# Flag products moved from between a chunk's scores and their copy to its first quarter of queries

### What does this kernel compute?

```python
kw = kT[src, :, etype]                  # one row per edge, gathered
m = vT[src, :, etype]
a = jnp.einsum('ehd,ehd->eh', kw, q[dst]) * pri[:, etype].T / SQRT_D
att = edge_softmax(a, dst, n)           # softmax over the edges of one destination
msg = (m * att[:, :, None]).reshape(-1, H * HS)
hag = jax.ops.segment_sum(msg, dst, num_segments=n)
```

### What does the change do?

For each chunk, the two small products that spread its flags into `turn_ps` are issued after the first quarter's keys have been used, ahead of the first quarter of the next chunk's queries. The wait for the flags' loads goes with them. The turn of the scores now raises `s_turn` by itself; the products come earlier in TensorE's order, so the semaphore still covers them.

```diff
                         for q in range(3):
                             pe.wait_ge(s_kq[b], i * 4 + q + 1)
+                            if q == 0:
+                                pe.wait_ge(s_flag[b], (i + 1) * 32)
+                                for d in range(2):
+                                    pe.matmul(turn_ps[:, 1 + d, :], spread[:], flag[:, b, d, :], start=True, stop=True)
                             spread_q(pe, slow, 1 - b, q, i + b)
                         pe.wait_ge(s_score[b], (i + 1) * 4)
-                        pe.transpose(turn_ps[:, 0, :], score[:], ident[:])
-                        pe.wait_ge(s_flag[b], (i + 1) * 32)
-                        for d in range(2):
-                            last = pe.matmul(turn_ps[:, 1 + d, :], spread[:], flag[:, b, d, :], start=True, stop=True)
-                        last.then_inc(s_turn[b], 1)
+                        pe.transpose(turn_ps[:, 0, :], score[:], ident[:]).then_inc(s_turn[b], 1)
                         spread_q(pe, slow, 1 - b, 3, i + b)
```

### What does the profiler show before the change?

The page is one execution under the profiler, slowest core; times in us unless marked ns, Lnnn a source line. Parts: engine busy times, 40 slices in busy tenths (PEclk is TensorE's granted clock), DMA queues, the critical chain, the costliest instruction groups (busy, mean ns, idle before and its releaser), DMA issues. The chain is left out here.

```text
span 5959.1 us, 75979 instructions
## 1 busy us (share of the span) xinstructions
PE 3884.6 (65%) x19279; PEld 2905.0 (49%) x19280; DVE 3573.7 (60%) x6758; ACT 1663.9 (28%) x4125; POOL 3940.2 (66%) x3960
## 2 busy tenths in 40 slices
PE   2888856666666666665388876666666666666424
PEld 1222345555555555554133335555556566555424
DVE  3554556666666666665566656666666666666557
ACT  0444511111111111111266651222222222222226
POOL 5556477777777777776133337777777777777565
PEclk8888866766766776676599997666666666766656
DMA  7999856666666666666289976666666666666511
GB/s 132 380 356 368 352 153 183 183 186 186 187 183 186 184 191 182 184 185 175 58 365 372 376 299 174 186 185 190 186 184 190 191 185 184 193 187 185 134 40 34
DMA packets 412467, 1226.67 MB, mean 206 GB/s; under 512 B 169539, under 2 KB 222791, under 8 KB 362018
## 3 DMA queue, kind: packets, MB, share of 16 engines
q0 software_dynamic: 202768, 852.28, 44.2%
q1 hardware_dynamic: 121302, 144.14, 12.0%
q10 hardware_dynamic: 88036, 226.86, 10.1%
HBM read 576.49 MB, written 718.81 MB: 217 GB/s over the span
## 5 line engine op out<-in xcount | busy, mean ns | idle before, releaser
L1138 POOL DMA_INDIRECT kv_e<-table_d,row_s x1568 | 1544.2, 985 | 489.6 <-issue 486.3
L1138 POOL DMA_INDIRECT kv_e_<-table_d,row_s_ x1568 | 1538.1, 981 | 485.1 <-issue 480.8
L1307 PE MATMUL sum_ps_<-pv_,to_rank_ 128*128 128x136 f32 x3136 | 630.4, 388 | 148.5 <-DVE pv_ L1225 148.5
L1307 PE MATMUL sum_ps<-pv,to_rank 128*128 128x136 f32 x3136 | 603.4, 376 | 148.3 <-DVE pv L1225 148.3
L1307 PEld LDWEIGHTS sum_ps_<-pv_,to_rank_ 128*128 128x128 f32 x3136 | 611.1, 292 | 176.8 <-issue 176.8
L1307 PEld LDWEIGHTS sum_ps<-pv,to_rank 128*128 128x128 f32 x3136 | 584.2, 280 | 176.6 <-issue 176.6
L1273 PE MATMUL qe_ps<-q_w,of_rank 128*128 (+1 forms) x3168 | 538.9, 328 | 154.1 <-DVE kq L1204 117.9
L1273 PE MATMUL qe_ps_<-q_w_,of_rank_ 128*128 (+1 forms) x3168 | 530.3, 326 | 119.3 <-DVE kq_ L1204 95.1
L1204 DVE TENSOR_TENSOR kq<-kv_e,qe_ps 128x512 f32<-128x512 f32 x392 | 268.2, 684 | 543.8 <-DMA kv_e<-table_d,row_s 543.5
L1204 DVE TENSOR_TENSOR kq_<-kv_e_,qe_ps_ 128x512 f32<-128x512 f32 x392 | 268.2, 684 | 510.3 <-DMA kv_e_<-table_d,row_s_ 510.1
L1273 PEld LDWEIGHTS qe_ps<-q_w,of_rank 128*128 128x128 f32 x3168 | 469.5, 230 | 214.4 <-issue 202.0
(11 more groups left out here) (401 smaller groups left out, 6487.8 us busy)
## 6 DMA issues: line engine op xcount, KB each, us to landing
part_d<-sums ACTq DMA_DIRECT2D x98, 1088.0 KB, 4.6
part_d<-sums_ ACTq DMA_DIRECT2D x98, 1088.0 KB, 4.8
local_b<-local_d SPq DMA_DIRECT2D x100, 512.0 KB
local_b_<-local_d SPq DMA_DIRECT2D x100, 512.0 KB
kv_e<-table_d,row_s POOLq DMA_INDIRECT x1568, 2.7
kv_e_<-table_d,row_s_ POOLq DMA_INDIRECT x1568, 2.8
q_w<-q_d SPq DMA_DIRECT2D x100, 64.0 KB
q_w_<-q_d SPq DMA_DIRECT2D x100, 64.0 KB
```

What stands on the lines that cost most here:

```text
L1138: pool.indirect_dma_start(out=kv_e[:, b, t, :], out_offset=None, in_=table_d, in_offset=bass.IndirectOffsetOnAxis(ap=row_s[:, b, t:t + 1], ...
L1307: last = pe.matmul(sum_ps[:, n % 3, (t - t0) * REC:(t - t0 + 1) * REC], to_rank[:, b, t, :], pv[:, b, t, :], start=True, stop=True)
```

### How fast was the old version?

| | |
|---|---|
| Median of 3 runs | 5966.14 us (5964.56 to 5966.78) |
| Profiled execution: time, span | 5960.97 us, 5959.1 us |
| GpSimd (POOL) busy | 3940.2 us, 66% |
| TensorE (PE) busy | 3884.6 us, 65% |
| VectorE (DVE) busy | 3573.7 us, 60% |
| ScalarE (ACT) busy | 1663.9 us, 28% |
| Granted TensorE clock, mean | 0.724 |

### Faster or slower?

About level: a run takes 0.39% more time than it did.

The changed kernel took 5989.48 us, median of ten runs (5975.38 to 5996.03), against 5965.35 us for the kernel before beside it (5951.33 to 5973.82): a ratio of 1.0039, 95% interval 1.0028 to 1.0049. It is slower by 24 us, where a gain of 2.4 us was forecast. The profiled execution took 5981.39 us, 20.4 us above that of before.

The account below looks back on a forecast made before the run. The prediction took GpSimd's gathers to bound the edge stage, at 20.7 us a chunk. Only the tails of the two layers were to shrink, by 2 x 1.2 = 2.4 us, giving 5963.5 us, range 5954 to 5972 us.

Parts of the forecast that it names:

- GpSimd sets the pace: Edge stage: GpSimd's gathers bound it; GpSimd waited for VectorE's messages only 1.8 us in 2000 us.
- What leaves the chain becomes a wait of VectorE: Scores to messages: 1.22 us of products leaves; VectorE finishes messages sooner and waits longer for the next gathered rows.
- The products find room on TensorE: Flag products on TensorE: they fit into its idle time of 3.8 to 4.7 us before each turn of the scores.
- The tail of 2.4 us: Behind the last gather of each layer's edge stage, the chain sets the end: 2 x 1.2 = 2.4 us saved.
- the whole chunk period is GpSimd's own work: Edge stage: sixteen gathers, 16 x (985 + 312) ns, make 20.7 us a chunk, against 20.48 us between turns of scores.
- The other side: Gather length depending on VectorE and transfers: 10 ns off each of 3136 gathers gains 31 us, 5935 us; chance of faster 0.10.

### Why was the prediction wrong?

**Main cause.** The change made VectorE early, and GpSimd paid. An indirect gather that starts while VectorE runs a comparison whose two inputs are both in SBUF stands still until about 0.56 us into the comparison's 0.68 us, so a gather of 946 ns takes up to 1.48 us. In the changed kernel 309 gathers were held in this way for 85.7 us together, before it 221 for 55.8 us. With one of the two inputs put into PSUM, and the comparisons still made, no gather was held by them: the changed kernel fell from 5989.5 to 5910.2 us, the kernel before from 5965 to 5903.6 us, and the gap of 24 us between them to 6.6 us, in ranges that overlap.

**GpSimd sets the pace: right.** The forecast said that gathers in an unbroken row set the chunk's period and that the chain from scores to messages does not. After the change GpSimd's idle time in the gathers was 974.5 us, against 974.7 us before, and it waited for messages 0.3 us in the 2000 us in which it had waited 1.8 us.

**What leaves the chain becomes a wait of VectorE: right.** VectorE's waits for gathered rows, ahead of its products of keys and queries, went from 543.5 + 510.1 us in the two layers to 659.8 + 662.9 us.

**The products find room on TensorE: right.** With the products done ahead, and done again in the old place so that the chain ran as late as before, the kernel took 5964.65 us, a ratio of 0.9997 to the kernel before.

**The tail of 2.4 us: about right.** From the start of a layer's last gather to the end of its last sums the two traces have 21.2 and 20.4 us before, 19.1 and 19.6 us after: 2.9 us less. (5966.1 - 2.4 is 5963.7 us, where the forecast has 5963.5; this changes nothing.)

**The step that failed: "the whole chunk period is GpSimd's own work".** The forecast added a chunk up from 16 gathers of 981 or 985 ns and took this mean for a constant of GpSimd. It is 946 ns plus holds: 500 of 3136 gathers were over 970 ns before the change, nearly all held by VectorE's two kinds of mask comparisons, and they carried 113 us. That part depends on where VectorE stands when a gather starts, and the change moves VectorE. The gathers went from 3082.2 to 3100.4 us, 18.2 us more, against 2.9 us saved at the tails; the remaining 5 us of the 20.4 us between the two profiled executions lie outside the gathers and their tails, 3.7 us of it ahead of the first gather, where the change does nothing.

**The other side was named, but priced as a gain.** The forecast said that gathers might depend on what VectorE does beside them and priced 10 ns a gather at 31 us, as a gain; that the shift could also lengthen them it said without a price, with a chance of 0.08 for a loss of over 0.2%. It was 5.8 ns a gather, as a loss. The lengths in the timeline before were in sight, 0.94 to 0.97 us in most and 1.00 to 1.47 us in five of 36, and each of the long ones overlapped one of VectorE's two kinds of mask comparisons. Two of them, each behind the comparisons that it starts in:

```profile
4001.98 1.29 DVE L1187 TENSOR_TENSOR to_rank_<-lane,local_c 128x512 f32<-128x512 f32 x2 [1.00 <-PE sum_ps_ L1307]
...
4002.84 1.26 POOL L1138 DMA_INDIRECT kv_e_<-table_d,row_s_  x1 [0.31 <-issue]
...
4012.78 1.67 DVE L1182 TENSOR_SCALAR of_rank_<-local_b_,part 128x512 f32<-128x512 bf16 x4
...
4013.17 1.00 POOL L1138 DMA_INDIRECT kv_e_<-table_d,row_s_  x1 [0.31 <-issue]
```

That should have made the range wide on both sides.

**How an earlier VectorE comes to hold more gathers.** In each chunk VectorE makes two pairs of comparisons with both inputs in SBUF, one behind the second and one behind the third quarter of the products of keys and queries. About as many gathers start in the second pair before the change as after it (196 and 201); what changed is where in it they start. When VectorE runs from the first pair to the second without a wait, the pairs stand 2.52 us apart, and two gathers take 2 x 1.25 us. A gather that the first pair held goes on 0.56 us into a comparison, so the second gather behind it starts near the same point of the second pair and is hardly held, 29 ns a chunk before the change. When the third quarter has to wait for gathered rows, this step is lost, gathers start anywhere in the second pair, and it held them for 259 ns a chunk before and 217 ns after. Before, 39 of 196 chunks waited there; after, 177. So the second pair held gathers for 14.6 us before and 39.8 us after, while the first pair went from 43.4 to 45.9 us. With the flag products left out altogether, so that the chain ran early with nothing done ahead, 128 chunks waited there, and the kernel took 5978.2 us: 13 of the 24 us come with the earlier chain alone. That the remainder goes by the same comparisons is shown by its going with them, to within 6.6 us; why the place of the products makes that wait more frequent stays open.

### What carries over to other kernels?

Where indirect DMAs set the pace, split their mean length into its floor and its outliers, and look at which VectorE operation each outlier starts in; what is above the floor depends on the phase of the two engines, and making VectorE earlier can cost: here 24 us. What helped here is one of two inputs in PSUM in the operations that run beside gathers: a copy of 16 columns a chunk gave back 62 us to the kernel before. Work taken off a chain that the pacing engine does not wait for brings the tail of the stage at most, here 2.9 us.

### What did the runs show of the hardware?

A VectorE `tensor_tensor` of 683 ns with both inputs in SBUF holds an indirect gather on GpSimd that starts inside it: 1353 ns if the gather starts 100 to 200 ns into it, 1049 ns at 400 to 500 ns, 946 ns at 600 to 700 ns. Gathers that had started just before the operation were not held: in the kernel before, 138 started within 0.2 us ahead of a pair of comparisons, and none took over 950 ns. The same operation with one input in PSUM, 680 ns, holds none (404 gathers, 945 ns on average). A `tensor_scalar` from bf16 in SBUF, 481 ns, holds gathers too (1215 ns on average at 100 to 200 ns into it).

The Trainium skill, page "SBUF — State Buffer", section "Who interferes with whom", tells of a probe in which `tensor_tensor` did not stall DMAs, and infers that this is because descriptor generation needs the write interface. The indirect gathers of this kernel are stalled by one, with 1353 ns for 946, and for them the measurement decides. That it is the reading of their row numbers from SBUF that is held was not tried.
